# Feed-forward layer norm moved into the attention output projection, and the first FFN bias added by TensorE

### Which function is being tuned?

```python
xn = layernorm(x)                                   # x: (4, 4096, 2048)
out = x + attn(xn) + ffn(xn)
# attn: 16 heads of 128, rotary, softmax; ends with  a @ Wo.T + bo
# ffn, mx_quant: blocks of 32 along the contraction axis share an exponent, 8 bits
x = bf16_round(xn)
h = bf16_round(layernorm(x) * ln_w + ln_b)
h = bf16_round(mx_quant(h) @ mx_quant(W1).T + b1)   # W1: 8192 x 2048
h = bf16_round(gelu_tanh(h))
h = bf16_round(mx_quant(h) @ mx_quant(W2).T + b2)   # W2: 2048 x 8192
return bf16_round(x + h)
```

### Which lines change?

The layer norm of ph5a is done in ph4, tile by tile behind the projection's eviction; ph5a is gone. The transposing loads of xlqt stand in ph5b, among the loads of w1, and the first step waits for them tile by tile. In ph5b the bias b1 is added by a product of ones with a float32 row on TensorE, ScalarE copies the sum out of PSUM ahead of its gelu, and VectorE only quantizes. The scratch of the norm is partly bfloat16 or reused in place.

```diff
@@ ph4
             @engs.gpsimd
...
+                def xq_pump(upto_i):
+                    while xq_pump.done < min(upto_i, NT5):
+                        i = xq_pump.done
+                        g.wait_ge(sem("v_x5"), i + 1)
+                        rec5["xq", i] = R_GS.issue(
+                            g, xlnq_h[i * 128:(i + 1) * 128, :],
+                            xlq5[:, i % 2, :])
+                        xq_pump.done = i + 1
...
+                    xq_pump(tcg)
+                xq_pump(NT5)
...
             @engs.vector
...
+                for tcg in range(TOWN // 128):
+                    v.wait_ge(sem("t_mo"), tcg + 1)
+                    if tcg >= 2:
+                        R_GS.wait(v, rec34["aostore", tcg - 2])
+                    for fs in range(4):
+                        e2 = v.signal_next("v_eo") if fs == 3 else v
+                        e2.tensor_copy(aot[:, tcg % 2, fs * 512:(fs + 1) * 512],
+                                       aops[:, tcg % 2, fs * 512:(fs + 1) * 512])
+                    ln5_chunk(tcg)
@@ ph5b, sync
-                rec5b["b1"] = R_SY.issue(sy, b1s[:], b1_t)
-                for fs in range(NFS):
+                rec5b["b1"] = R_SY.issue(sy, b1r[:], b1[None, :])
+
+                def w1fs(fs):
                     if fs >= 2:
                         sy.wait_ge(sem("t_fs"), fs - 1)
...
+                def wbtk(fs):
                     for k in range(16):
...
+                def xlt(j):
+                    for ec in range(NEC):
+                        rec5b["xlt", ec, j] = R_SY.issue(
+                            sy, xlqt[:, ec, j * 128:(j + 1) * 128],
+                            xlnq_h[j * 128:(j + 1) * 128,
+                                   ec * 128:(ec + 1) * 128],
+                            transpose=True)
+
+                w1fs(0)
+                for j in range(4):
+                    xlt(j)
+                w1fs(1)
+                for j in range(4, NT5):
+                    xlt(j)
+                wbtk(0)
+                wbtk(1)
+                for fs in range(2, NFS):
+                    w1fs(fs)
+                    wbtk(fs)
@@ ph5b, tensor
-                for ec in range(NEC):
-                    for i in range(NT5):
-                        R_SY.wait(t, rec5b["xlt", ec, i])
...
-                            t.wait_ge(sem("v_e1"), gidx - 3)
+                            t.wait_ge(sem("s_e1"), gidx - 3)
                         po = h1ps[:, gidx % 4, :]
                         for ec in range(NEC):
-                            mm1 = t.matmul(po, xlqt[:, ec, tcb * 128:(tcb + 1) * 128],
-                                           w1t[:, fs % 2, ec, :],
-                                           start=(ec == 0), stop=(ec == NEC - 1))
+                            if fs == 0:
+                                R_SY.wait(t, rec5b["xlt", ec, tcb])
+                            t.matmul(po, xlqt[:, ec, tcb * 128:(tcb + 1) * 128],
+                                     w1t[:, fs % 2, ec, :],
+                                     start=(ec == 0), stop=False)
+                        mm1 = t.matmul(po, ones_r[0:1, 0:128],
+                                       b1r[0:1, fs * 512:(fs + 1) * 512],
+                                       start=False, stop=True)
@@ ph5b, scalar
-                    sc.wait_ge(sem("v_e1"), gidx + 1)
+                    sc.wait_ge(sem("t_m1"), gidx + 1)
+                    sc.signal_next("s_e1").activation(g1b[:, pa, :],
+                                                      h1ps[:, pa, :], AF.Copy)
                     if gidx >= 4:
                         sc.wait_ge(sem("v_gq"), gidx - 3)
@@ ph5b, vector
-                    v.signal_next("v_e1").tensor_tensor(
-                        g1b[:, pa, :], h1ps[:, pa, :],
-                        b1s[:, (gidx // NTC5) * 512:(gidx // NTC5 + 1) * 512],
-                        ALU.add)
...
+                    v.wait_ge(sem("s_g1"), gidx + 1)
                     if gidx >= 4:
-                        v.wait_ge(sem("s_g1"), gidx - 3)
...
+                        R_GS.wait(v, rec5b["gq", gidx - 4])
+                    emit_quant2(v, g2b[:, pa, :],
+                                gqb[:, pa, :], 16,
+                                q6am[:, pa, :], q6sc[:, pa, :],
+                                q6iv[:, pa, :], q6dv[:, pa, :], None, sig="v_gq")
```

More of the change, by code:

```diff
@@ L759, in build @@
     aops = ps("aops", [128, 2, E], ph4_st)
+    xft = sb("xft", [128, 2, E], BF16, ph4_st)
+    jnk5 = sb("jnk5", [128, E], BF16, ph4_st)
+    xlnp = sb("xlnp", [128, E], F32, ph4_st)
+    xln5 = sb("xln5", [128, E], BF16, ph4_st)
+    stat5 = sb("stat5", [128, 2, 8], F32, ph4_st)
+    lnw_s = sb("lnw_s", [128, E], F32, ph4_st)
+    lnb_s = sb("lnb_s", [128, E], F32, ph4_st)
+    q5am = sb("q5am", [128, 64], F32, ph4_st)
+    q5sc = sb("q5sc", [128, 64], F32, ph4_st)
+    q5iv = sb("q5iv", [128, 64], F32, ph4_st)
+    q5dv = sb("q5dv", [128, E], F32, ph4_st)
+    xlq5 = sb("xlq5", [128, 2, E], BF16, ph4_st)
+    rec5 = {}
+    rec5b = {}
+    NT5 = TOWN // 128
     with phase("ph4", run=(upto >= 4)) as engs:
@@ L764, in _ @@
             def _(g):
+                def xq_pump(upto_i):
[6 more added lines that the diff above has]
+                        xq_pump.done = i + 1
+                xq_pump.done = 0
                 for tcg in range(TOWN // 128):
@@ L773, in _ @@
                 rec34["bo"] = R_SY.issue(sy, bo_r[:], bo[None, :])
+                rec5["lnw"] = R_SY.issue(sy, lnw_s[:], lnw_t)
+                rec5["lnb"] = R_SY.issue(sy, lnb_s[:], lnb_t)
+                for i in range(NT5):
+                    if i >= 2:
+                        sy.wait_ge(sem("v_x5"), i - 1)
+                    rec5["xf", i] = R_SY.issue(sy, xft[:, i % 2, :],
+                                               xn_h[i * 128:(i + 1) * 128, :])
             @engs.tensor
@@ L783, in _ @@
                     pt = aops[:, tcg % 2, :]
-                    tsl = slice((tcg % 4) * 128 + (tcg // 4) * 512,
-                                (tcg % 4) * 128 + (tcg // 4) * 512 + 128)
                     for os_ in range(4):
@@ L876, in _ @@
                     xt = xft[:, pa, :]
-                    sc.activation(jnk5[:, 0, :], xt, AF.Copy,
+                    sc.activation(jnk5[:], xt, AF.Copy,
                                   accum_out=stat5[:, pa, 0:1])
                     sc.signal_next("s_st5").activation(
-                        jnk5[:, 1, :], xt, AF.Square, accum_out=stat5[:, pa, 1:2])
+                        jnk5[:], xt, AF.Square, accum_out=stat5[:, pa, 1:2])
                     sc.wait_ge(sem("v_t5"), i + 1)
@@ L893, in _, with ln5_chunk @@
                 inv_n = 1.0 / E
-                for i in range(NT5):
+                def ln5_chunk(i):
                     pa = i % 2
@@ L919, in _ @@
                     v.wait_ge(sem("s_af5"), i + 1)
-                    v.tensor_mul(xlnw[:], xlnp[:], lnw_s[:])
-                    v.tensor_add(xln5[:], xlnw[:], lnb_s[:])
+                    v.tensor_mul(xlnp[:], xlnp[:], lnw_s[:])
+                    v.tensor_add(xln5[:], xlnp[:], lnb_s[:])
                     if i >= 2:
@@ L924, in _ @@
                     emit_quant2(v, xln5[:], xlq5[:, pa, :], 64,
-                                q5am, q5sc, q5iv, q5dv, q5y, sig="v_x5")
-    ph5a_st.close()
+                                q5am, q5sc, q5iv, q5dv, None, sig="v_x5")
+                for tcg in range(TOWN // 128):
[7 more added lines that the diff above has]
+                    ln5_chunk(tcg)
+    ph4_st.close()
+    ph34_st.close()
     ph5b_st = contextlib.ExitStack()
+    xlqt = sb("xlqt", [128, NEC, TOWN], BF16, ph5b_st)
     w1t = sb("w1t", [128, 2, NEC, 512], BF16, ph5b_st)
@@ L933, in build @@
     gqb = sb("gqb", [128, 4, 512], BF16, ph5b_st)
-    b1s = sb("b1s", [128, F1], F32, ph5b_st)
+    b1r = sb("b1r", [1, F1], F32, ph5b_st)
     wbt = sb("wbt", [128, 4, 512], BF16, ph5b_st)
@@ L985, in _ @@
                                        transpose=True)
+                def xlt(j):
[16 more added lines that the diff above has]
+                    wbtk(fs)
             @engs.tensor
             def _(t):
-                for ec in range(NEC):
-                    for i in range(NT5):
-                        R_SY.wait(t, rec5b["xlt", ec, i])
+                R_SY.wait(t, rec5b["b1"])
                 for fs in range(NFS):
@@ L1019, in _ @@
             def _(v):
-                R_SY.wait(v, rec5b["b1"])
                 for gidx in range(NG5):
                     pa = gidx % 4
-                    v.wait_ge(sem("t_m1"), gidx + 1)
+                    v.wait_ge(sem("s_g1"), gidx + 1)
                     if gidx >= 4:
-                        v.wait_ge(sem("s_g1"), gidx - 3)
-                    v.signal_next("v_e1").tensor_tensor(
-                        g1b[:, pa, :], h1ps[:, pa, :],
-                        b1s[:, (gidx // NTC5) * 512:(gidx // NTC5 + 1) * 512],
-                        ALU.add)
```

(3 more changed lines are left out.)

### What did one profiled run look like?

How to read it: one execution, slowest core, us unless ns; L and a number is a source line. 1 busy time by engine, 2 the same in 40 slices (tenths; PEclk the granted TensorE clock), 3 DMA queues, 4 the chain that set the end, 5 groups by cost and what they waited for, 6 DMA issues and landing times. The chain is left out here.

```text
span 8047.4 us, 87950 instructions; the slowest of 8 cores (7932.2 to 8047.4 us)
## 1 busy us (share of the span) xinstructions
PE 5587.8 (69%) x21186; PEld 1897.1 (24%) x21186; DVE 3769.4 (47%) x6073; ACT 1877.3 (23%) x2598; POOL 774.3 (10%) x1437
## 2 busy tenths in 40 slices
PE   2657995993878878788787900555555657776867
PEld 1222332331111111111112300222222222332323
DVE  2554662111767767677674165566666660101011
ACT  2420000001656656566561031011111100000000
POOL 0000002551000000000000000111111110000000
PEclk9777897996888888888888955788888888898988
DMA  6434214225333343433431022333333335647563
GB/s 136 149 108 86 58 53 92 65 53 78 104 105 108 105 106 102 113 96 108 105 104 50 36 66 61 95 88 87 91 89 87 85 93 148 169 127 178 155 166 127
DMA packets 1098662, 811.37 MB, mean 101 GB/s; under 512 B 856084, under 2 KB 987188, under 8 KB 1089588
## 3 DMA queue, kind: packets, MB, share of 16 engines
q1 hardware_dynamic: 920790, 442.76, 23.6%
q0 software_dynamic: 96736, 262.26, 10.5%
q10 hardware_dynamic: 80640, 100.70, 4.3%
HBM read 438.36 MB, written 226.51 MB: 83 GB/s over the span
## 5 line engine op out<-in xcount | busy, mean ns | idle before, releaser
L1002 PE MATMUL h1ps<-w1t,xlqt 128*128 128x512 bf16 x4096 | 931.2, 388 | 1044.6 <-DMA w1t<-w1q_h 954.6
L174 ACT ACTIVATE p_t<-sps,cneg_s 128x512 bf16<-128x512 f32 x2048 | 1407.0, 687 | 905.8 <-PE sps L686 622.3
L445 PE MATMUL vps<-wbuf,xnt 128*128 128x512 bf16 x5120 | 1280.3, 408 | 469.2 <-DMA xnt<-xn_h 335.3
L1146 PE MATMUL h2ps<-w2t,gqt 128*128 128x512 bf16 x4096 | 982.5, 400 | 359.7 <-DMA gqt<-gq_h 213.5
L686 PE MATMUL sps<-qth,kth 128*128 128x512 bf16 x2048 | 839.9, 410 | 387.3 <-DMA vh<-v_h 387.3
L663 PE MATMUL avp<-p_t,vh 128*128 128x512 bf16 x2048 | 822.7, 402 | 1.6 <-ACT p_t L174 1.5
L665 PE MATMUL ssum<-p_t,onec 128*1 128x512 bf16 x2048 | 809.5, 395 | 0.0
L445 PEld LDWEIGHTS vps<-wbuf,xnt 128*128 128x128 bf16 x5120 | 501.1, 103 | 1160.3 <-issue 822.6
L1002 PEld LDWEIGHTS h1ps<-w1t,xlqt 128*128 128x128 bf16 x4096 | 401.2, 99 | 1574.9 <-issue 1132.1
L1146 PEld LDWEIGHTS h2ps<-w2t,gqt 128*128 128x128 bf16 x4096 | 403.7, 101 | 950.9 <-issue 547.3
L174 DVE CAST h2s<-h2ps 128x512 bf16<-128x512 f32 x64 | 44.3, 692 | 1241.8 <-PE h2ps L1154 1236.9
(11 more groups left out here) (101 smaller groups left out, 4110.2 us busy)
## 6 DMA issues: line engine op xcount, KB each, us to landing
qw_in<-w SPq DMA_DIRECT2D x256, 512.0 KB, 4.1
w2t<-w2qT_h ACTq DMA_DIRECT2D x512, 128.0 KB, 3.9
w2t<-w2qT_h SPq DMA_DIRECT2D x512, 128.0 KB, 3.7
xbuf<-xs SPq DMA_DIRECT2D x32, 1024.0 KB, 5.3
w1q_h<-qout POOLq DMA_DIRECT2D x128, 256.0 KB, 4.4
w2q_h<-qout POOLq DMA_DIRECT2D x128, 256.0 KB, 4.2
gq_h<-gqb POOLq DMA_DIRECT2D x256, 128.0 KB, 2.0
w2qT_h<-wbt POOLq DMA_DIRECT2D x256, 128.0 KB, 2.1
```

Of the source, the lines that this page charges most:

```text
L174: ins = fn(*a, **k)
L445: t.matmul(po, xnt[:, j % 2, ec, tsl], wbuf[:, ec, fs * 512:(fs + 1) * 512], start=(ec == 0), stop=False)
L1002: mm1 = t.matmul(po, xlqt[:, ec, tcb * 128:(tcb + 1) * 128], w1t[:, fs % 2, ec, :], start=(ec == 0), stop=(ec == NEC - 1))
L1146: t.matmul(h2ps[:, tt_, :], gqt[:, hf * 32 + fc, tt_ * 128:(tt_ + 1) * 128], w2t[:, hf, fc, :], start=(hf == 0 and fc == 0), stop=False)
```

### How fast was the old version?

| what | before |
|---|---|
| time, median of 2 runs | 8127.35 us (8103.25 to 8151.44) |
| the profiled execution's own time | 8048.92 us |
| its span, slowest core (cores 7932.2 to 8047.4) | 8047.4 us |
| PE busy | 5587.8 us (69%) |
| DVE busy | 3769.4 us (47%) |
| ACT busy | 1877.3 us (23%) |
| mean granted TensorE clock, core 6 | 0.834 |
| ph4, granted clock, from 4400 to 4600 us | 1.00, 783 matmuls |
| ph5a, from 4700 to 4900 us | no matmul, DVE busy 73%, clock 0.50 |
| ph5b, from 5200 to 6600 us | PE busy 58 to 62%, DVE 64 to 66%, clock 0.82 to 0.85 |
| first and last matmul of ph5b start | 5076.4 and 6588.2 us |
| per group of ph5b on DVE: bias addition; quantization | 0.69 us; 0.69 + 4 x 0.18 + 0.69 + 0.43 + 0.69 us |

### What happened to the run time?

Change in run time: -2.1%.

The changed kernel takes 7880.81 us (median of 11 runs, 7858.3 to 8256.2), the kernel before 8106.12 us (10 runs, 7987.7 to 8215.09). The ratio is 0.9792, 95% interval 0.9726 to 0.9857.

What follows compares the result with a forecast made beforehand. The prediction took the eight cores as bound twice by one chain each, at the layer norm after the projection and in the first FFN product's steps. 30 us plus some 50 us made about 80 us off: 8045 us, between 7940 and 8140.

Steps and rivals of the forecast that it cites:

- The merged layer norm: Output projection with norm: ends near 4737 us in place of 5043; FFN step 2 starts near 5240, before 5269: 30 us won.
- The step after that: First FFN product after step 2: twelfth group's quantization, freeing the w1 loads, comes 3 to 4 us earlier, some 50 us over 14 steps.
- The way to the other side: First FFN product: w1 wait stays 33 us behind longer bias products; 14 steps cost 200 us more, about 8300 us.
- The float32 bias product: First FFN product, on TensorE: two passes, 1.1 us; groups take 4.6 us as in the projection and set the pace.

Runs made afterwards that it cites:

- second comparison: The changed kernel run once more, unaltered, against the kernel before: ratio 0.9811 (0.9693 to 0.9928), lowest run 7856.61 against 7975.5 us.

### Why was the prediction wrong in size and right in mechanism?

The forecast was 80 us less than 8127, 8045 us; the median measured is 7880.81 and the ratio 0.9792 (0.9726 to 0.9857). **The main cause of the gain is the shorter step of the first FFN product** (16 steps of 16 groups each): it went from 96.6 to 90.6 us, which over 13 steps is 79 of the 122 us won on a core that kept its clock. With the bias moved to TensorE and ScalarE alone the stretch from the projection to the next stage shrank by 91 us; with the layer norm merged alone by 20 us, ratio 0.9975. **What failed in the forecast is the size of one term, the 3 to 4 us a step, which measured 5.3 to 6.0, and the time it set out from**: two runs at 8127 us, while the same kernel takes 7976 us where no core's clock is lowered.

- **The merged layer norm (forecast: the two stages end 306 us earlier, 30 us of it left at step 2).** Right, for both parts of the change together. The two stages took 423 us in place of 729, and the w1 loads for step 2 came 30 to 38 us earlier on cores 4 to 7 (with the norm alone, 5 to 12). The rest went where the forecast put it: the 256 transposing loads of xlqt, which ran beside the norm, now hold the queue for 322 to 329 us, and the w2 loads behind them keep GpSimd waiting 321 us and VectorE 224. With twelve w2 loads put among them, that point came 18 us earlier still.

- **The step after that (forecast: 3 to 4 us each, some 50 us over 14 steps).** This is the term that was mis-sized: it measured 5.3 to 6.0 us, 69 to 79 us over 13 steps. The mechanism held. In a step TensorE starts, the twelfth group is quantized and stored, the last w2 load goes out, and only then the 16 w1 loads. From TensorE's start to the w1 loads it is 68.3 us after the change and 73.9 before (means on core 7); from there to TensorE's next start 22.3 and 22.7. The forecast's 3 to 4 us covers the quicker groups, 4.61 us in place of 4.84: in the step looked at, the twelfth quantization starts 50.7 us after the first in place of 53.6. What it lacked is that the first quantization starts sooner as well, 9.3 us after TensorE in place of 11.2, since VectorE no longer evicts the next group before it quantizes one. Without the bias product the steps were about 85 us; with the w1 loads ahead of the w2 loads 76, and the time 0.9579 of before, since TensorE no longer waits for the chain.

- **The way to the other side (forecast: TensorE still waits 33 us a step behind longer groups, 8300 us).** It didn't come. The wait fell from 32 to 15 us, because it is not fixed: the w1 loads follow the twelfth group's quantization, and the longer groups of TensorE fill time that was spent waiting. The bias product isn't free, though: with it left out the steps were 6 us shorter still.

- **The end of the stage** gave 5 to 6 us more, which the forecast's sum didn't name. VectorE is less far behind: on core 7 its last quantization ends 6 us after the start of TensorE's last product, before 24 us.

- **What the terms don't explain.** They give 106 to 122 us, 1.3 to 1.5%, and so do the whole kernels at equal clock: on dies that kept their clock each core's span is 103 to 124 us shorter, and lowest run against lowest gives 129 and 119 us. The medians differ by 225 us and the ratio stands at 2.1%, with 1.4% at the end of its interval. Of the 164 us between forecast and measured median the terms make some 26 to 42. Most of the rest is the base: 8103 and 8151 us, while runs of that same kernel reach from 7976 to 8331 with the granted clock. The median of the changed kernel fell among its runs at full clock (6 of 11 within 25 us of the lowest); that is luck, since in a second comparison 2 of 12 did, and the medians differed by 144 us. The forecast's range of 7940 to 8140 allowed for an error in the terms and too little for this. That the changed kernel is granted a full clock more often isn't shown: 30 of its 52 recorded dies were, and 27 of 52 before.

- **TensorE's clock.** The granted clock is 0.50, the lower level of 1.2 GHz, in the old norm stage, where there are no products, and after each wait of 14 us the first 16 products take 6.48 us in place of 3.63. The Trainium skill (TensorE: Matmul & The Clock Gate, What's actually happening) says that an idle array is throttled to half rate by default and that activity releases it; by that, the trace agrees. The forecast did not name this slow start, and lost nothing by it: it is there before too (33 products in 9.88 us after a wait of 33 us, where 16 take 3.61).

- **The float32 bias product** was taken as 1.1 us and two passes from the projection. It is 1.06 us from its start to the next group's (1.12 with the pipeline's end; two recorded instructions), 4.8 times the 0.22 us of a bfloat16 product. The Trainium skill (FP8 and Floating Point Precision, TensorE Precision Notes) counts four passes for true FP32; the time is nearer to that, the count of recorded instructions isn't.

### What carries over to other kernels?

When one queue carries loads that are due at different times, what the queue must wait for before the urgent ones sets the stage: find the wait that holds the load ahead of them, and see whether the order can change before any engine's work is cut. Work that is taken from the pacing engine is worth the change of pace times the groups up to that wait, and besides what the first of them no longer stands behind; work put on another engine costs nothing only while its groups stay shorter than the pacing engine's. A stage hidden behind another gives little if its loads then stand bare in the next (here 20 of 304 us). And set a forecast's base on more than two runs where one kernel's runs scatter by 4%.

### What did the runs show that was not expected?

- A stage that TensorE paces shows a lower granted clock in its length, one that VectorE paces hardly does. In the second profile of the changed kernel, cores 0 and 1 were granted 0.80 in the middle of the first FFN product and took 97.3 to 97.4 us a step, cores 2 to 7 0.91 to 0.92 and 90.5 to 91.1. In the kernel with the layer norm merged alone, where VectorE still sets the pace, cores 0 and 1 were granted 0.74 to 0.75 and took 97.1 to 97.2 us, the others 0.84 to 0.85 and 96.0 to 96.6. So at the lower clock the changed step is no shorter than the old one.
- The clock fell for two cores of a die and not for all four: while cores 0 and 1 had 0.80 in that stage, 2 and 3 of the same die had 0.92; these had had a low stretch of their own in the projections ahead of attention (0.75 to 0.76 from 1500 to 2000 us).
- A transposing load holds the queue about 1.3 us whether it brings 128 rows (64 in 82.45 us) or 512 (16 in 20.69 us).
- GpSimd, which stores both streams in program order, turns one late w2 load into a standstill of VectorE (224 us), which has no tile in common with w2: its own stores stand behind w2's.
